# Squares and their sums of RMS norms, divided between ScalarE and VectorE

### What is the reference?

```python
def rmsnorm(x, w):
    return x * jax.lax.rsqrt(jnp.mean(x * x, axis=-1, keepdims=True) + EPS) * w
...
for l in range(N_LAYERS):            # the third layer: 4 sublayers
    h = rmsnorm(x, n1[l])
    ...                              # self attention, x = x + o
    h2 = rmsnorm(x, n2[l])
    ...                              # cross attention, x = x + oc
    h3 = rmsnorm(x, n3[l])
    x = x + jax.nn.silu(h3 @ Wg[l].T) * (h3 @ Wu[l].T) @ Wd[l].T
return rmsnorm(x, nf)
...
h = x + rmsnorm(o @ wo, attn_norm_w)     # the first layer's feed-forward part
return h + rmsnorm(ffn, ff_norm_w)       # and rmsnorm(moe_out, moe_norm_w)
```

### What was edited?

In RMS norms and in additions with a norm the even tiles' squares and sums stay with VectorE, and those of the odd tiles are taken by ScalarE, as an activation Square with an accumulated sum. ScalarE first waits for a first square of VectorE, then takes its two squares of the half (in the addition four), waits for them by a new semaphore and for VectorE's, and takes the root.

```diff
@@ norm @@
-                    for n in half:
+                    for n in half[0::2]:
                         nc.vector.scalar_tensor_tensor(core.junk[:, n, :], src[:, n, :], 1.0, src[:, n, :], ALU.mult,
                                                        ALU.mult, accum_out=core.mean_var[:, n, 1:2]).then_inc(means_ready, 1)
...
             warm(core, ACT.Sqrt)
-            for half in halves:
+            for k, half in enumerate(halves):
                 columns = slice(half[0], half[-1] + 1)
-                act.wait_ge(means_ready, half[-1] + 1)
+                if mode == "rms":
+                    act.wait_ge(means_ready, k * NTB // 2 + 1)
+                    for n in half[1::2]:
+                        nc.scalar.activation(core.junk[:, n, :], src[:, n, :], ACT.Square,
+                                             accum_out=core.mean_var[:, n, 1:2]).then_inc(squares_ready, 1)
+                    act.wait_ge(squares_ready, (k + 1) * NTB // 2)
+                    act.wait_ge(means_ready, (k + 1) * NTB // 2)
+                else:
+                    act.wait_ge(means_ready, half[-1] + 1)
                 nc.scalar.activation(core.root[:, columns], core.mean_var[:, columns, 1], ACT.Sqrt, bias=core.eps_col(eps),
                                      scale=1.0 if mode == "layer" else 1.0 / P).then_inc(root_ready, 1)
@@ rms_add @@
             warm(core, ACT.Sqrt)
-            act.wait_ge(means_ready, NT)
+            act.wait_ge(means_ready, 1)
+            for n in range(1, NT, 2):
+                nc.scalar.activation(core.junk[:, n, :], v[:, n, :], ACT.Square,
+                                     accum_out=core.mean_var[:, n, 1:2]).then_inc(squares_ready, 1)
+            act.wait_ge(squares_ready, NT // 2)
+            act.wait_ge(means_ready, NT // 2)
             nc.scalar.activation(core.root[:, :], core.mean_var[:, :, 1], ACT.Sqrt, bias=core.eps_col(eps),
                                  scale=1.0 / P).then_inc(root_ready, 1)
...
-            for n in range(NT):
+            for n in range(0, NT, 2):
                 nc.vector.scalar_tensor_tensor(core.junk[:, n, :], v[:, n, :], 1.0, v[:, n, :], ALU.mult, ALU.mult,
                                                accum_out=core.mean_var[:, n, 1:2]).then_inc(means_ready, 1)
```

More of the change, by code:

```diff
@@ L164, in norm @@
     banks = (0, 0, 0, 0, 1, 1, 2, 2)
-    with core.stage(12) as (block, (stats_ready, means_ready, root_ready, rstd_ready, scaled_by_vector, scaled_by_scalar,
+    with core.stage(13) as (block, (squares_ready, stats_ready, means_ready, root_ready, rstd_ready, scaled_by_vector, scaled_by_scalar,
                                   shift_ready, turned, landed, turned_out, beside_1, beside_2, *_)):
@@ L292, in rms_add @@
     nc = core.nc
-    with core.stage(5) as (block, (means_ready, root_ready, rstd_ready, scaled, added, *_)):
+    with core.stage(6) as (block, (squares_ready, means_ready, root_ready, rstd_ready, scaled, added, *_)):
         @block.scalar
```

### What did one profiled run look like?

One profiled execution on the slowest core, in us unless ns is written; L12 is line 12 of the kernel. 1 busy time (PEld: TensorE's weight loads), 2 busy tenths in 40 slices (PEclk: granted clock), 3 DMA queues, 4 the chain that ended last, 5 costly groups with the idle time before them and its releaser, 6 DMA issues. The chain is left out here.

```text
span 1638.1 us, 23901 instructions
## 1 busy us (share of the span) xinstructions
PE 1389.7 (85%) x8983; PEld 895.5 (55%) x8985; DVE 959.1 (59%) x2435; ACT 709.0 (43%) x1484; POOL 201.9 (12%) x196
## 2 busy tenths in 40 slices
PE   5789796889789887996889888997659799996998
PEld 4456453556456453664446544555424577775676
DVE  4567564654667645666467556676454477776333
ACT  2355422232365434554265444554324366664211
POOL 0233000200033011422024020421000000000000
PEclk9899897889899898999899999999869699998999
DMA  3100000110000000000000000000010200000000
GB/s 118 51 9 2 1 1 19 59 59 1 1 20 1 1 18 20 1 1 8 12 20 2 1 18 1 20 1 0 18 54 1 105 1 2 1 1 1 1 1 14
DMA packets 5433, 27.28 MB, mean 17 GB/s; under 512 B 656, under 2 KB 3024, under 8 KB 4560
## 3 DMA queue, kind: packets, MB, share of 16 engines
q1 hardware_dynamic: 5328, 25.79, 4.3%
HBM read 25.26 MB, written 0.52 MB: 16 GB/s over the span
## 5 line engine op out<-in xcount | busy, mean ns | idle before, releaser
L605 DVE TENSOR_REDUCE minus_max<-ps 128x2 f32<-128x256 f32 (+1 forms) x320 | 249.0, 819 | 102.6 <-PE ps L597 102.4
L887 ACT ACTIVATE scratch<-ps 128x512 f32<-128x512 f32 (+1 forms) x480 | 220.1, 538 | 176.3 <-PE ps L810 176.1
L869 POOL TENSOR_TENSOR k_head<-stacks,consts 128x512 f16<-128x512 f16 x140 | 145.0, 1040 | 540.9 <-remote 333.6
L595 PE MATMUL ps<-k_head,stacks 128*128 128x128 f16 (+3 forms) x640 | 163.9, 310 | 15.4 <-POOL k_head L869 11.1
L808 PE MATMUL ps<-stacks,k_head 128*128 128x512 f16 (+3 forms) x640 | 162.1, 308 | 4.7 <-DVE stacks L918 3.9
L1029 PEld LDWEIGHTS ps<-weights,hidden 128*128 128x128 f32 x1216 | 143.6, 192 | 25.6 <-issue 23.4
L1029 PE MATMUL ps<-weights,hidden 128*128 128x128 f32 x1216 | 144.2, 275 | 1.0 <-DVE hidden L1082 1.0
L597 PE MATMUL ps<-masks 128*128 128x128 bf16 x640 | 130.8, 224 | 0.0
L1082 DVE TENSOR_TENSOR hidden<-hidden,ps 128x512 f32<-128x512 f32 x88 | 60.4, 688 | 111.2 <-ACT hidden L1062 111.0
L810 PE MATMUL ps<-masks 128*128 128x128 bf16 x640 | 124.3, 223 | 0.0
L1062 ACT ACTIVATE hidden<-ps 128x512 f32<-128x512 f32 x88 | 52.6, 597 | 151.2 <-PE ps L1008 151.2
(11 more groups left out here) (283 smaller groups left out, 2479.2 us busy)
## 6 DMA issues: line engine op xcount, KB each, us to landing
weights<-in_l3f SPq DMA_DIRECT2D x1, 4184.0 KB, 12.8
weights<-in_l2a SPq DMA_DIRECT2D x5, 707.5 KB, 4.1
weights<-in_l1f SPq DMA_DIRECT2D x1, 3076.0 KB, 10.4
weights<-in_l2b SPq DMA_DIRECT2D x4, 768.5 KB, 4.3
weights<-in_l0f SPq DMA_DIRECT2D x1, 2756.0 KB, 9.5
weights<-in_l3x SPq DMA_DIRECT2D x1, 2126.0 KB, 7.8
weights<-in_l0x SPq DMA_DIRECT2D x1, 2114.0 KB, 10.0
weights<-in_l2f SPq DMA_DIRECT2D x1, 1616.5 KB, 8.0
```

The costliest lines, as they stand in the source:

```text
L595: nc.tensor.matmul(out[:, 0:(i + 1) * P], core.q_stack[:, c, b * S + i * P:b * S + (i + 1) * P], core.k_head[:, (u % 2) * HPC + 2 * pair + ...
L605: return core.nc.vector.tensor_reduce(core.minus_max[:, u % 2, i, first:first + HROWS + 1:HROWS], banks[:, :, 0:(i + 1) * P], AX.X, ALU.ma ...
L869: nc.gpsimd.tensor_tensor(core.k_head[:, (u % 2) * HPC + j, :], core.k_stack[:, c, b * S:(b + 1) * S], core.consts["stack_rows"][:, j:j + ...
L887: nc.scalar.activation(core.head_probs[:, (u % 2) * HPC + j, at:at + w], ps[:, bank, 0:w], ACT.Exp, scale=float(HD) ** -0.5).then_inc(exp_ ...
```

### How long did it take before?

| | before |
|---|---|
| median of 3 runs | 1639.8 us (1637.16 to 1640.3) |
| profiled execution: time, span | 1640.09 us, 1638.1 us |
| TensorE matmul busy | 1389.7 us (85%) |
| TensorE weight loads busy | 895.5 us (55%) |
| VectorE busy | 959.1 us (59%) |
| ScalarE busy | 709.0 us (43%) |
| GpSimd busy | 201.9 us (12%) |
| mean granted clock of TensorE, share of full speed | 0.917 |

### What did the forecast say?

The path was taken to be the norms' chain of squares, root, reciprocal, scaled rows and transposes, with TensorE idle. Losses of 12 us at eight block-opening norms and 4 us elsewhere gave +16 us, 1656 us, range 1647 to 1664.

### Did it help?

The kernel needs nearly the same time, 0.43% more.

The changed kernel took 1645.95 us (median of 8 runs, 1643.46 to 1648.97) against 1638.86 us (8 runs, 1637.16 to 1641.43): 7.1 us slower, ratio 1.0043, 95% interval 1.0031 to 1.0054. In a later set of runs, beside other kernels, it took 1647.21 us against 1639.54 us (ratio 1.0045, 1.0030 to 1.0061). The execution profiled here is the fastest of the eight, 1643.46 us; its span of 1641.6 us lies only 3.5 us above the one before, so the reading goes by stages and not by the two spans.

A forecast was written before the change was run, and what follows sets the result against it.

The forecast's parts named there:

- That the table load, hidden until then, comes to lie in front of ScalarE's squares: Norms that begin a block: VectorE's eight squares were mostly hidden behind the load; ScalarE's four would come after it.
- what VectorE saves doesn't end last: Norms that begin a block: VectorE saves 0.85 us, but this is not the part that ends last.
- the price of a square on ScalarE: All changed norms and additions: about 0.40 us per tile on ScalarE, against about 0.21 us on VectorE.
- 1.7 us of lateness of the second root: Norm that opens a layer: second root near 435.95 instead of 434.27, 1.7 us later than before.
- nearly all of this lateness, 1.5 us, reaches TensorE at each of eight norms, 12 us: Eight norms that begin a block: ScalarE's scaling of tile 1 stands behind the second root, so TensorE loses 1.5 us each.
- The places with an early table: Table loaded early: 0.5 us later at four norms after the attention output, 0.3 us at three additions.
- The last addition: Addition with a norm that opens a block: 1.4 us later, counted in the 4 us outside the eight norms.
- Square might force further table loads: Between squares and roots: if Square forced loads of 1.28 us, the time would pass 1690 us; chance 6%.
- the faster side: Eight early-table sites gain 0.5 us each, 1636 us, if squares took 0.2 us and waits hid late roots; faster 4%.

### Why was the prediction wrong?

The direction and the mechanism were right, the size was not: forecast was 1656 us, +16 us, in a range from 1647 to 1664 us; measured were 1645.95 us, +7.1 us. The main cause of the loss is that ScalarE's squares stand behind its table load. In the nine places where a norm or an addition begins a block, a load of 1.28 us starts together with VectorE's first square, and a warm-up activation follows it; only then does ScalarE take its squares, and at the loop's first norm its second root starts 2.97 us after VectorE's first square, where it had been 1.82 us. With the squares still divided and the root's table loaded at the end of the block before, the kernel took 1640.33 us against 1640.35 us for the kernel before, ratio 0.9996 (0.9987 to 1.0006): the loss is gone. Dividing the squares only in the seven places that lie within a block cost nothing either (0.9995, 0.9986 to 1.0005), and the earlier load with nothing divided gained nothing (1.0002, 0.9994 to 1.0011).

- **That the table load, hidden until then, comes to lie in front of ScalarE's squares** was right, and so was that what VectorE saves doesn't end last.
- **The step that failed is the price of a square on ScalarE.** The prediction took 0.40 us per tile, from an activation of 0.39 us with a pointer scale and a read of the sum of 0.19 us. The trace shows 0.29 us from one square to the next: the square takes 0.29 us and the read runs beside its end and the next start. Four tiles make 0.44 us less at each place; with it the forecast 1.7 us of lateness of the second root becomes about 1.2 us (measured: 2.97 - 1.82 = 1.15 us). The Trainium skill ("ScalarE: Activation LUTs", What ACT_TABLE_LOAD costs) gives 186 ns + 0.833 ns per element for an activation with immediate scale and bias, 93 ns more for a pointer operand and 93 ns of overlap between neighbours. By that I estimate 293 ns for one square of 128 elements per partition; this case's trace agrees, 293 ns in the median of 48.
- **That nearly all of this lateness, 1.5 us, reaches TensorE at each of eight norms, 12 us**, was too much for two reasons. The first is the price: the four third norms of a pass lost 0.97 to 1.23 us each, and of the first norms the one that enters the loop lost 1.09 us, which is nearly all of the 1.15 us that were there to lose. The second is that the three first norms after it lost only 0.04, 0.56 and 0.81 us: there TensorE's transposes had already begun late before the change, 3.06 to 3.51 us after the first square against 2.25 us elsewhere, so part of the lateness probably fell into a wait that was there (what TensorE waits for, the profile does not show; the same three places, with their squares undivided, take between 5.49 and 6.36 us in three traces, so the single differences are uncertain). Together the eight lost 6.95 us instead of 12.
- **The places with an early table were taken too dear, by the same price.** Forecast were 0.5 us lost at each norm after the attention output and 0.3 us at each of three additions; measured were 0.09 us lost and 0.17 us gained. The last addition, which opens a block, lost 0.88 us instead of 1.4 us. Together 0.73 us instead of 4.
- **That Square might force further table loads** (6%) did not come: 44 loads before and after. Nor did the faster side, a square of 0.2 us and a gain of 0.5 us at eight places with an early table: there are seven such places, and together they gained 0.15 us.
- **What was not in the sum at all is TensorE's clock.** Place by place the loss adds up to 7.68 us, close to the measured 7.1 us. But dividing only at the nine block starts gives the same sum in its traces (7.6 and 7.7 us) and took only 3.7 us more than the kernel before on one chip and 1.5 us on another (ratios 1.0022 and 1.0013). In its second trace what lies between the places was 7.0 us shorter than before, with TensorE at the 1.2 GHz level for 217 us there against 229 us; in the second trace of the changed kernel it was 1.0 us longer, with 240 us. Over all executions the changed kernel had a mean granted clock of 0.9129 (14 executions, mean 1646.5 us), the kernel divided at block starts only 0.9163 (24, 1642.7 us), the kernel before 0.9159 (52, 1640.0 us). A straight line with one slope for all six kernels gives 0.9 us less per 0.001 more of the clock; at a clock of 0.915 the three stand at 1644.6, 1643.9 and 1640.8 us. So most of the gap between the first two goes with the clock. Why TensorE stands less time at 1.2 GHz in one of them stays open; no run isolates it, and the agreement of 7.68 us with 7.1 us is therefore in part chance.

### What carries over to other kernels?

Before work is given to an idle engine, look at what that engine does in those microseconds: a table load that cost nothing while another engine worked beside it is in front of every instruction that is moved there. A load placed at the end of the block before made the division free here (ratio 0.9996), but not profitable: a square with its sum takes 0.29 us on ScalarE against 0.21 us on VectorE, the roots stand in the same queue, and the second root came 1.97 us after the first square even then, against 1.82 us with nothing divided. Price an instruction by the distance between two neighbours of its kind, not by adding durations that overlap.

### What did the runs show of the hardware that was not expected?

What a microsecond of waiting cost at the end depended, in these traces, on what TensorE's clock did after it. From the first norm of the second pass to the last addition the kernel before took 562.38 us. In one trace the changed kernel took 6.13 us more, with 5.07 us more at the norms in that part; in one with the squares divided at block starts only it was 0.93 us more, with 4.57 us more at the norms. In that part TensorE stood at the 1.2 GHz level for about 82 us before, 99 us in the changed kernel and 89 us in the other (from the granted clock in steps of 1 us). How the two part is seen beside another trace of the changed kernel, in which the third norm of the second pass begins at the same time: after it that trace returned to 2.4 GHz only after 788 us, with a granted clock of 0.50 from 780 to 788 us, the one with block starts only already between 784 and 788 us (0.72 in that stretch). Differences of some microseconds between kernels of this length are therefore read from the stages and from the clock between them rather than from one span.
